# Graph network kernel: the copy of x is issued after the table's shift and four blocks of row loads, which now sit in a ring of four

## The diff under test

The x copy no longer waits for the index loads but for the two transfers of the shift and for the rows of blocks 0 to 3. Those row loads are issued by the setup from the SyncE queue, into a ring of four buffers in a part of `HDW` that is free then. In layer 0 the load issued in step i is that of block i + 4, and it comes after the weights of that step instead of ahead of them. The semaphores `gotatt` and `gotrow`, one of each per buffer, take the place of `att0`, `att1`, `row0` and `row1`.

```diff
--- before.py
+++ after.py
@@ -302,6 +302,16 @@
     HS = g["HS"]
     return (HS[:, 0:3 * ROWS].rearrange("p (d r) -> p d r", d=3),
             HS[:, 3 * ROWS:9 * ROWS].rearrange("p (w d r) -> p w d r", w=2, d=3))
+
+
+def load_rows(e, g, i):
+
+    r = i % RING
+    for q in range(Q):
+        e.dma_start(g["att"][32 * q:32 * q + 32, r].rearrange("p c d -> p (c d)"),
+                    g["attr3"][i * P + q * EC:i * P + q * EC + P, :].rearrange("c d -> (c d)").partition_broadcast(32)).then_inc(g["gotatt"][r], 16)
+    for q in range(Q):
+        e.dma_start(g["row"][:, r, q * P:(q + 1) * P], g["srcflat"][i * P + q * EC:i * P + q * EC + P].partition_broadcast(P)).then_inc(g["gotrow"][r], 16)
 
 
 def setup(nc, g):
@@ -370,6 +380,9 @@
             e.dma_start(tsh[1:HR, :, :], tt[0:HR - 1, :, :]).then_inc(s["shift"], 16)
             e.dma_start(tsh[0:1, 1, :], tt[HR - 1:HR, 0, :]).then_inc(s["shift"], 16)
             e.wait_ge(s["flat"], 96)
+            e.wait_ge(s["tails"], 32)
+            for i in range(RING):
+                load_rows(e, g, i)
 
         @block.scalar
         def _(e):
@@ -389,7 +402,10 @@
             for r in g["runs"]:
                 e.dma_start(r[EP:EP + P, :], zero[:, 0:F]).then_inc(s["pads"], 16)
             e.dma_start(g["attr16"][E:EP, :].rearrange("(p n) f -> p (n f)", p=120), zero[0:120, 0:80]).then_inc(s["pads"], 16)
-            e.wait_ge(s["idx"], 16 * 10)
+            e.wait_ge(s["shift"], 32)
+            for r in range(RING):
+                e.wait_ge(g["gotatt"][r], 64)
+                e.wait_ge(g["gotrow"][r], 64)
             e.dma_start(g["table"][0:N, :].rearrange("(p n) f -> p (n f)", p=XP), a["x"].rearrange("(p n) f -> p (n f)", p=XP)).then_inc(g["copied"], 16)
             e.dma_start(g["attr16"][0:E, :].rearrange("(p n) f -> p (n f)", p=1000), a["attr16"].rearrange("(p n) f -> p (n f)", p=1000)).then_inc(s["attr"], 16)
             e.wait_ge(s["vec"], 16 * len(early))
@@ -609,7 +625,7 @@
 
     a, V, BD, sb, psum, ident = g["a"], g["V"], g["BD"], g["sb"], g["psum"], g["ident"]
     with ExitStack() as c:
-        s = sems(c, nc, "l0", "const bsame blast perm vec wcd same g hit cp pk base bk sent row0 row1 att0 att1 " + ln_sems("e")
+        s = sems(c, nc, "l0", "const bsame blast perm vec wcd same g hit cp pk base bk sent " + ln_sems("e")
                  + " xt gau g2 g3 ex m mw hi r1 mid lo sc eq cb ld0 ld ld2 ld3 addi sum av pad")
         xd = psum(c, "xd", [P, P])
         cen, var, pw = psum(c, "cen", [P, P]), psum(c, "var", [P, P]), psum(c, "pw", [P, P])
@@ -619,9 +635,9 @@
         before = sb(c, "before", [P, P])
         gx = g["gx0"]
         x, sq, sd, h, m = (sb(c, n, [P, P]) for n in ("x", "sq", "sd", "h", "m"))
-        att, gq, gs = sb(c, "att", [P, 2, P, 3]), sb(c, "gq", [P, 3, P]), sb(c, "gs", [P, P])
+        gq, gs = sb(c, "gq", [P, 3, P]), sb(c, "gs", [P, P])
         picked, found = sb(c, "picked", [P, Q, P]), sb(c, "found", [P, Q, PART])
-        row, S = sb(c, "row", [P, 2, Q * P]), sb(c, "S", [P, Q, Q * P], BF16)
+        S = sb(c, "S", [P, Q, Q * P], BF16)
         one, rest = sb(c, "one", [P, 1], BF16), sb(c, "rest", [P, 1, Q, F])
         mw3 = sb(c, "mw3", [P, Q, 3, F], BF16)
         junk, sc, cb, ld = sb(c, "junk", [P, Q, P]), sb(c, "sc", [P, Q]), sb(c, "cb", [P, 2, Q]), sb(c, "ld", [P, Q])
@@ -648,14 +664,11 @@
 
             def load(i, k, j):
 
-                after(e, s["gau"], i - 1)
-                after(e, s["lo"], i - 1)
-                for q in range(Q):
-                    e.dma_start(att[32 * q:32 * q + 32, k, :, :].rearrange("p c d -> p (c d)"),
-                                g["attr3"][bass.ds(i * P + q * EC, P), :].rearrange("c d -> (c d)").partition_broadcast(32)).then_inc(s[f"att{k}"], 16)
-                for q in range(Q):
-                    e.dma_start(row[:, k, q * P:(q + 1) * P], g["srcflat"][bass.ds(i * P + q * EC, P)].partition_broadcast(P)).then_inc(s[f"row{k}"], 16)
-            staged(e, (0, load), (0, weights))
+                if i + RING < BLOCKS:
+                    after(e, s["gau"], i + 1)
+                    after(e, s["lo"], i + 1)
+                    load_rows(e, g, i + RING)
+            staged(e, (0, weights), (0, load))
             e.wait_ge(s["blast"], 16 * Q)
             e.wait_ge(s["vec"], 16 * len(late))
             e.wait_ge(s["wcd"], 16 * len(folded))
@@ -745,11 +758,11 @@
                 e.copy(x[:, :], xd[:, :]).then_inc(s["xe"], 1)
 
             def squares(i, k, j):
-                after(e, s[f"att{k}"], 64 * j)
+                e.wait_ge(g["gotatt"][i % RING], 64 * (i // RING + 1))
                 after(e, s["g3"], i)
                 after(e, s["ex"], i)
                 for d in range(3):
-                    mm = e.activation(gq[:, d, :], att[:, k, :, d], ACT.Square, bias=V[f"mu{d}"], scale=V[f"sg{d}"])
+                    mm = e.activation(gq[:, d, :], g["att"][:, i % RING, :, d], ACT.Square, bias=V[f"mu{d}"], scale=V[f"sg{d}"])
                 mm.then_inc(s["gau"], 1)
 
             def gaussian(i, k, j):
@@ -808,14 +821,14 @@
             def shared(i, k, j):
                 after(e, s["ld3"], i)
                 copy(e, sc[:, :], tiles(g["srcE"], i)).then_inc(s["sc"], 1)
-                after(e, s[f"row{k}"], 64 * j)
+                e.wait_ge(g["gotrow"][i % RING], 64 * (i // RING + 1))
                 after(e, s["sc"], i + 1)
                 after(e, s["sum"], i)
                 for q in range(Q):
-                    e.tensor_scalar(S[:, q, :], row[:, k, :], sc[:, q:q + 1], None, ALU.is_equal).then_inc(s["eq"], 1)
+                    e.tensor_scalar(S[:, q, :], g["row"][:, i % RING, :], sc[:, q:q + 1], None, ALU.is_equal).then_inc(s["eq"], 1)
                 after(e, s["hit"], Q * (i - 1))
                 for h in range(2):
-                    e.tensor_scalar(G[:, k, h, :], row[0:HR, k, :], g["tops"][:, h:h + 1], None, ALU.is_ge).then_inc(s["g"], 1)
+                    e.tensor_scalar(G[:, k, h, :], g["row"][0:HR, i % RING, :], g["tops"][:, h:h + 1], None, ALU.is_ge).then_inc(s["g"], 1)
 
 
                 for q in range(Q):
@@ -2114,6 +2127,11 @@
         g["wc"], g["bcv"] = g["MSG"][0:DH, TABW + 2:TABW + 2 + DI], g["MSG"][0:DI, TABW + 2 + DI:TABW + 3 + DI]
         g["gx0"] = g["HDW"][:, 8:8 + XRING // 2].rearrange("p b w c -> p (b w c)").rearrange("p (r q f) -> p r q f", r=XRING, q=Q)
         g["gotx"] = [nc.alloc_semaphore(f"x_got{r}") for r in range(XRING)]
+        spare = g["HDW"][:, 36:50].rearrange("p b w c -> p (b w c)")
+        g["row"] = spare[:, 0:RING * Q * P].rearrange("p (r c) -> p r c", r=RING)
+        g["att"] = spare[:, RING * Q * P:RING * (Q + 3) * P].rearrange("p (r c d) -> p r c d", r=RING, d=3)
+        g["gotatt"] = [nc.alloc_semaphore(f"att_got{r}") for r in range(RING)]
+        g["gotrow"] = [nc.alloc_semaphore(f"row_got{r}") for r in range(RING)]
         g["copied"] = nc.alloc_semaphore("x_copied")
         g["BD"] = {n: g["bds"][:, j, :] for j, n in enumerate(BDS)}
         g["V"] = {n: g["vecs"][:, j:j + 1] for j, n in enumerate(VECS)}
```

## The program it belongs to

```python
def _L0_gnn_ref(x, edge_index, pseudo, mu, sigma, W, b):
    diff = pseudo[:, None, :] - mu[None, :, :]
    logw = jnp.sum(-0.5 * diff ** 2 / (1e-14 + sigma[None] ** 2), axis=-1)
    gaussian = jnp.exp(logw)
    msg = x[col] * gaussian
    out = jax.ops.segment_sum(msg, row, num_segments=x.shape[0])
    return out @ W.T + b

edge_index = jnp.stack([src, dst])
h = jnp.maximum(_layernorm(x, axis=-1), 0.0)
x = x + _L0_gnn_ref(h, edge_index, edge_attr_3, ...)
h = jnp.maximum(_layernorm(x, axis=-1), 0.0)
x = x + _L1_gnn_ref(h, edge_index, edge_attr_3, ...)
...
```

## Baseline

| | |
|---|---|
| time, median of three | 4579.04 us (4578.92 to 4589.01) |
| the profiled execution's own time | 4544.6 us |
| its span | 4542.8 us |
| GpSimd busy | 2647.4 us, 58% |
| VectorE busy | 3301.8 us, 73% |
| TensorE busy | 2796.7 us, 62% |
| x copy issued by ScalarE | at 10.00 us |
| GpSimd's first fetch of x rows | at 20.52 us |
| last VectorE instruction of the setup | at 76.31 us |
| first transfer of layer 0 issued | at 80.96 us |

### Profiler output for the unedited kernel

How to read it: one execution, slowest core, us unless ns; L and a number is a source line. 1 busy time by engine, 2 the same in 40 slices (tenths; PEclk the granted TensorE clock), 3 DMA queues, 4 the chain that set the end, 5 groups by cost and what they waited for, 6 DMA issues and landing times. The chain is left out here.

```text
span 4542.8 us, 45858 instructions
## 1 busy us (share of the span) xinstructions
PE 2796.7 (62%) x11009; PEld 1576.9 (35%) x11009; DVE 3301.8 (73%) x7249; ACT 1459.5 (32%) x3159; POOL 2647.4 (58%) x2658
## 2 busy tenths in 40 slices
PE   1655554455467764777647776555477677578753
PEld 1544443222223233323333333333133233256643
DVE  2767674766689998999888888656588688767521
ACT  1555553333322222333223332223234334223221
POOL 4788876777711126555466665766455355477476
PEclk9555555667789998999989999655688788889876
DMA  7333332343322211444214442599674463389300
GB/s 188 54 50 47 49 50 45 101 106 102 97 73 65 67 53 38 64 67 68 51 36 72 71 67 53 43 64 65 65 83 77 57 81 72 52 38 37 17 11 10
DMA packets 371099, 284.81 MB, mean 63 GB/s; under 512 B 127330, under 2 KB 369924, under 8 KB 370151
## 3 DMA queue, kind: packets, MB, share of 16 engines
q0 software_dynamic: 92896, 35.52, 23.4%
q1 hardware_dynamic: 275678, 229.23, 17.4%
q10 hardware_dynamic: 2264, 17.12, 1.1%
HBM read 165.54 MB, written 132.81 MB: 66 GB/s over the span
## 5 line engine op out<-in xcount | busy, mean ns | idle before, releaser
L202 POOL DMA_INDIRECT gx<-runs,ptrI x800 | 757.2, 946 | 489.2 <-issue 219.2
L1143 PE MATMUL py<-Wl,TT 128*128 128x512 f32 x1200 | 623.6, 623 | 30.1 <-DVE prod L1233 30.1
L1090 POOL TENSOR_TENSOR zv<-zv,yz 128x500 f32<-128x500 f32 x150 | 186.6, 1244 | 607.5 <-DVE zv L1220 490.3
L189 POOL DMA_INDIRECT gx<-runs,ptrI x400 | 381.8, 954 | 140.7 <-issue 95.3
L1233 DVE TENSOR_TENSOR prod<-py,cf 128x512 f32<-128x512 f32 x600 | 409.7, 683 | 21.6 <-PE py L1143 18.5
L1242 DVE TENSOR_REDUCE msg<-prod 128x32 f32<-128x512 f32 x600 | 408.5, 681 | 20.6
L681 POOL DMA_INDIRECT table<-av,ai x200 | 324.7, 1623 | 113.4 <-issue 56.7
L1143 PEld LDWEIGHTS py<-Wl,TT 128*128 128x128 f32 x1200 | 206.2, 201 | 239.0 <-ACT TT L1177 95.2
L174 DVE RECIPROCAL sd<-sd 128x256 f32<-128x256 f32 (+1 forms) x150 | 222.4, 1483 | 55.5 <-ACT sd L111 53.3
L1177 ACT COPY TT<-ptt 128x512 f32<-128x512 f32 x150 | 87.9, 586 | 537.0 <-PE ptt L1134 537.0
L297 POOL DMA_INDIRECT HDW<-in_x,inI x200 | 205.9, 1029 | 90.9 <-issue 60.1
(11 more groups left out here) (389 smaller groups left out, 7501.1 us busy)
## 6 DMA issues: line engine op xcount, KB each, us to landing
yz<-yf SPq DMA_DIRECT2D x150, 250.0 KB, 2.9
yf<-zv SPq DMA_DIRECT2D x150, 250.0 KB, 2.4
runs<-ag SPq DMA_DIRECT2D x300, 64.0 KB, 1.5
gx<-runs,ptrI POOLq DMA_INDIRECT x1200, 5.4
row<-srcflat SPq DMA_DIRECT2D x200, 64.0 KB
xi<-xsd SPq DMA_DIRECT2D x100, 128.0 KB, 10.5
table<-in_x ACTq DMA_DIRECT2D x1, 12500.0 KB, 42.7
tb<-table SPq DMA_DIRECT2D x50, 250.0 KB
```

The costliest lines, as they stand in the source:

```text
L189: e.indirect_dma_start(dst[:, k, q, :], None, src, index_column(table, i, q)).then_inc(s[f"got{k}"], 16)
L202: e.indirect_dma_start(dst[:, r, q, :], None, src, index_column(table, i, q)).then_inc(s[f"got{r}"], 16)
L1090: e.tensor_tensor(zv[:, k], zv[:, k], yz[:, k], ALU.add).then_inc(s["zy"], 1)
L1143: e.matmul(py[bank[q]][:, :], TT[:, k, q, :], Wl[:, :, :], start=True, stop=True).then_inc(s["y"], 1)
```

## Timing with the edit

Change in run time: -0.23%.

| | before | after |
|---|---|---|
| median | 4584.65 us (21 runs) | 4575.47 us (21 runs) |
| ratio | | 0.9977, 95% interval 0.9968 to 0.9985 |
| the profiled execution's own time | 4544.6 us | 4573.86 us |
| its span | 4542.8 us | 4571.9 us |
| first transfer of layer 0 issued | 80.96 us | 100.14 us |

The kernel is faster by about 0.23%, some 10 us of the median. They are comparable where they are still in step, which is up to the phase behind layer 0 and well into the splines (the transfers that follow the first spline layer start at 1683.1 and 1675.1 us). There the new kernel is 8.4 us ahead at the last add and 8.4 at the gather behind it.

What follows compares the result with a forecast made beforehand. The prediction took a chain of waits to bound the kernel up to the first add, then GpSimd. Gains of 7.5 us at the head and 2 at the tail, about 10 us, gave 4569 us, with 4556 to 4581 holding it 8 times in 10.

Steps and rivals of the forecast that it cites:

- layer 0 would start 15 us later: Start of layer 0: at about 96 us instead of 80.96, as setup also waits for the attribute copy.
- win 3 us on the first squares: Start of layer 0: rows already there, so first squares run at about 97.5 us, 3 us earlier than before.
- what ends the setup: End of setup: it waits for the attribute copy, queued behind the x copy and landing near 92 us.
- The 4.5 us that I added for the passage into layer 0: Between setup and layer 0: 4.5 us from setup's last work to the first issue of layer 0.
- The head: Up to the first add: without the third squares' 4.5 us wait it goes out near 113.5 us, 7.5 us earlier.
- The middle: Layer 0 after the first add: the ring gives nothing while GpSimd is saturated, nearly so from 120 us on.
- The tail: Last dozen blocks of layer 0, where fetches have run out: may gain about 2 us, estimated from small waits left.

## Afterwards

### Why the prediction came out right, and which of its steps did not

**The gain.** I had forecast 4569 us from 4579, about 10 us less. Measured were 4575.47 from 4584.65 us in 21 runs each, a ratio of 0.9977, which is about 10 us, and 8.4 us at the last add of layer 0. The main cause is the larger lead of the row loads: a block's rows are requested once the squares of the block four earlier are done, not two. With the ring of four and this lead alone, loads inside layer 0 and the copy where it was, the kernel ran at 0.9980 of before (0.9968 to 0.9992), against 0.9977 for the whole change, and its first and last adds, at 117.3 and 726.6 us, were within 0.8 us of the whole change's.

**The early loads and the moved copy cancel.** I had said that layer 0 would start 15 us later, with its rows at hand, and win 3 us on the first squares. It started 19 us later and won nothing there: 100.83 us against 100.59. With the copy's wait put back and the early loads kept, layer 0 started at 87.1 us, the first add went out 13 us sooner than with the whole change, and the kernel took 0.9937 of before. The copy's move alone gave 1.0009 (0.9997 to 1.0021).

**The step that failed: what ends the setup.** I had made the setup wait for the attribute copy behind the x copy, and reckoned the start of layer 0 from its landing at 92 us as 96 us. The landing was right, 92.0 us, but it was not the last wait. GpSimd closes the setup with a drain, and that ended at 95.7 us, because the scattered fetches of x rows, issued by 71 us, were served only beside and behind the x copy, up to 92 us. Issuing the attribute copy ahead, so that it landed at 17 us, moved the start of layer 0 by less than 1 us, to 99.33. Taking the fetches out of the setup as well moved it to 57.44 us, while the copy still ran. The 4.5 us that I added for the passage into layer 0 were right: 4.4 us from the drain's end to 100.14, most of them 56 clears of semaphores, from 95.9 to 99.8 us. Before, the same drain ended at 74.05 us, hidden by VectorE's end at 76.5, which is why I had left it out.

**The head.** Before, the third squares waited 4.53 us for their rows. That wait went as forecast, also with the ring and its lead alone; the first add came 4.2 us sooner, not 7.5, as the start was 4 us later than reckoned.

**The middle.** I had called it GpSimd's alone, where the ring gives nothing. That held. Squares had waited for rows 49 times, 160.1 us in all, 118.1 of it here, and these waits are gone, yet from the first add to the last fetch of x rows it took 498.7 us, against 499.0 before. With the old lead or the new one, it was 497.6 to 500.4 us in all eight kernels that were traced.

**The tail.** I had put the gain behind the last fetch at 2 us, an estimate, and it was 4.0: 8.4 at the last add less 4.4 at the last fetch. With fetches spent, rows that are late reach the adds. GpSimd waited 7.8 us for indices there before and 2.6 after. With the early loads but the old lead of the later ones, first and last add were 613.7 us apart, as before (613.0), against 608.8 with the whole change, and GpSimd's wait for indices was back at 11.7 us.

So the sum came near partly by luck: the head's term was too large by 3.3 us and the tail's too small by 2.0.

### What to carry to other kernels

A wait that is taken away in a setup is worth only what the last of the setup's ends gives back: 39 us off the shift's wait, with the end of the setup later, gave a ratio of 1.0009. List every engine's end of the phase, the drains and the barrier's clears too, also those that are hidden today, before a large transfer is moved. Where an engine is as full as GpSimd was here (32.69 us of 40), rows that come late may cost nothing: without 118.1 us of waits for them the middle of layer 0 was 0.3 us shorter. Look for their price at the two ends, ahead of its first piece of work (4.53 us here) and behind its last other one (4.0 us). Here the large copy cost less when it was issued first and held up the row loads than when it was issued behind them and held up the scattered fetches on which the phase's end hung (first add at 104.0 against 117.05 us).

### What the runs showed of the hardware

GpSimd's drain waited here until its scattered fetches had been served, not only issued. In the kernel after, its last fetch of the setup ended in the profile at 70.94 us, the packets went on to 92, 21 us longer, and the drain ended at 95.7 after 39.67 us. Before, the last packet came at 72 us and the drain ended at 74.05; with the attribute copy ahead these were 91 and 94.9 us. With no fetch in the setup the drain took 43 ns.

Beside the x copy as many packets of the scattered fetches were served as of the copy. Packets, MB and share by queue, kernel after, first from 60 to 70 us (q10 carries the copies, q0 the fetches):

```profile
q10 hardware_dynamic: 62, 3.10, 95.2%
q0 software_dynamic: 63, 0.03, 1.5%
```

and, once the x copy has ended and only the end of the attribute copy is left in q10, from 88 to 91 us:

```profile
q10 hardware_dynamic: 18, 0.30, 24.4%
q0 software_dynamic: 274, 0.14, 23.1%
```

A packet of the copy holds 50 KB (3.10 MB in 62), one of the fetches 0.5 KB, so as many packets of each are about a hundredth by bytes: 6 fetch packets per us while the copy runs, 91 after. From 70 to 80 us the counts were 71 and 69, and from 30 to 40 us in the kernel before 65 and 65.
